# Values on 37-row groups in one run per half, with softmax, norm and routing set between the steps of the heads

**Profile.** One profiled execution on the slowest core, in us unless ns is written; L12 is line 12 of the kernel. 1 busy time (PEld: TensorE's weight loads), 2 busy tenths in 40 slices (PEclk: granted clock), 3 DMA queues, 4 the chain that ended last, 5 costly groups with the idle time before them and its releaser, 6 DMA issues.

```text
span 335.3 us, 5973 instructions
## 1 busy us (share of the span) xinstructions
PE 276.6 (83%) x2392; PEld 172.4 (51%) x2392; DVE 146.2 (44%) x392; ACT 77.8 (23%) x151; POOL 75.5 (23%) x83
## 2 busy tenths in 40 slices
PE   0398989989999889989978889799877767789964
PEld 0398656746667655754548643544524314344432
DVE  4898979958995740474174210111101001210013
ACT  3536574232133345223300120110101010010100
POOL 6050358866994220002000240000000000000000
PEclk9999999999999999979995999999999779999999
DMA  7999700000000069951051058999999999999953
GB/s 204 380 332 407 308 3 0 2 0 4 2 0 2 2 212 412 410 220 26 5 208 50 5 181 301 385 398 401 383 403 394 408 388 388 352 401 408 407 232 109
DMA packets 20679, 76.53 MB, mean 228 GB/s; under 512 B 1904, under 2 KB 2832, under 8 KB 20400
## 3 DMA queue, kind: packets, MB, share of 16 engines
q1 hardware_dynamic: 19248, 75.75, 59.9%
q10 hardware_dynamic: 1408, 0.47, 0.6%
HBM read 74.83 MB, written 0.92 MB: 226 GB/s over the span
## 4 chain that ended last, share of the span: by engine, by line
PE 31%; DVE 22%; DMA 22%; SPq 11%; ACT 5%; issue 4%; ACTq 2%; POOL 0%; DVEq 0%; POOLq 0%
DMA w_ring<-in_w 20%; PE bank L833 5%; PE bank L824 4%; PE bank L773 4%; SPq L276 3%; SPq L263 3%; PE bank L695 3%; PE bank L1097 3%; DMA tab<-in_tables 3%; DVE w_ring L1245 3%; SPq L273 3%; PE bank L847 2%; SPq L268 2%; ACTq L1504 2%; PE bank L1071 1%
## 5 line engine op out<-in xcount | busy, mean ns | idle before, releaser
L695 PEld LDWEIGHTS bank<-tab 128*128 128x128 f32 x354 | 46.3, 211 | 12.1 <-issue 11.0
L695 PE MATMUL bank<-tab 128*128 128x128 f32 x354 | 49.5, 299 | 2.4 <-DVE small L1176 1.7
L1476 DVE COPY r_p<-bank 128x512 f32<-128x512 f32 x16 | 11.1, 691 | 77.5 <-PE bank L1088 77.5
L1071 PE MATMUL bank<-w_ring,r_av 128*32 128x512 f32 x256 | 31.6, 624 | 9.3 <-DMA w_ring<-in_w 9.2
L1097 PE MATMUL bank<-w_ring,r_p 128*32 128x256 f32 x512 | 31.6, 395 | 7.1 <-DMA w_ring<-in_w 6.7
L678 ACT ACTIVATE r_p<-bank 128x512 f32<-128x512 f32 x16 | 9.1, 596 | 112.7 <-PE bank L1071 112.7
L1097 PEld LDWEIGHTS bank<-w_ring,r_p 128*32 128x32 f32 x512 | 16.8, 112 | 20.4 <-issue 11.6
L1071 PEld LDWEIGHTS bank<-w_ring,r_av 128*32 128x32 f32 x256 | 7.4, 112 | 30.2 <-issue 18.6
L1245 DVE TENSOR_TENSOR w_ring<-bank,tab 128x296 f32<-128x296 f32 x48 | 20.1, 457 | 5.8 <-PE bank L773 5.5
L773 PE MATMUL bank<-w_ring 128*64 128x296 f32 x128 | 19.4, 423 | 2.3 <-ACT ckv_dup L497 1.3
L833 PE MATMUL bank<-r_ot,r_av 128*128 128x296 f32 x64 | 19.7, 435 | 1.6 <-ACT r_ot L543 1.5
(11 more groups left out here) (160 smaller groups left out, 396.0 us busy)
## 6 DMA issues: line engine op xcount, KB each, us to landing
w_ring<-in_w SPq DMA_DIRECT2D x27, 2048.0 KB, 17.1
w_ring<-in_w SPq DMA_DIRECT2D x4, 1536.0 KB, 28.9
w_ring<-in_x SPq DMA_DIRECT2D x4, 672.0 KB, 11.0
w_ring<-in_w SPq DMA_DIRECT2D x4, 512.0 KB, 10.7
r_z<-in_w SPq DMA_DIRECT2D x1, 2048.0 KB, 8.4
w_ring<-in_wup SPq DMA_DIRECT2D x1, 1536.0 KB, 12.6
r_av<-in_wvo SPq DMA_DIRECT2D x1, 1536.0 KB, 19.6
out<-resid SPq DMA_DIRECT2D x4, 224.0 KB, 2.5
```

The source lines that it names most:

```text
L695: mm(bank[b][:, 0:128], ident[:, :], ident[:, :], start=True, stop=True)
L1071: last = mm(bank[n][32 * j:32 * j + 32, :], stage[:, g, c, j, :], w1_ring[:, GE * g + j, c * HID + n * 512:c * HID + (n + 1) * 512], start ...
L1476: v.tensor_copy(hT[:, 4 * k:4 * k + 4, :].rearrange("p k n -> p (k n)"), bank[2][:, :]).then_inc(s_the, 1)
```

**Timings so far.**

| what | value |
|---|---|
| measured time, median of 3 | 335.52 us |
| profiled execution, its own time | 337.07 us |
| its span in the profile | 335.3 us |
| TensorE matmul busy | 276.6 us (83%) |
| VectorE busy | 146.2 us (44%) |
| ScalarE busy | 77.8 us (23%) |
| GpSimd busy | 75.5 us (23%) |
| mean granted TensorE clock | 0.972 of full |

**Reference program.**

```python
# attention: 16 heads of 64, latents of 128
c_q = h @ w_down_q.T;  c_kv = h @ w_down_kv.T
q = rope((c_q @ w_up_q.T)...);  k = rope((c_kv @ w_up_k.T)...);  v = (c_kv @ w_up_v.T)...
attn = softmax(einsum('bhqd,bhkd->bhqk', q, k) * scale)
out = einsum('bhqk,bhkd->bhqd', attn, v) ... @ w_out.T + residual
# experts, on layernorm(h)
probs = softmax(einsum('bsd,ed->bse', x, gate_w) + gate_b, axis=-2)
vals, idx = top_k(probs over tokens, 8)
merged = einsum('bked,bke->bed', tokens[idx], vals)
o = gelu([merged, 1] @ w1[e]) ;  o = [o, 1] @ w2[e]
out = zeros.at[idx].add(o * vals)
```

**Change tried.** The two padded copies of the latents become one tile, and `values` slices rows 0 to 36 or 64 to 100 of both operands, so that each matmul contracts 37 rows. All eight images of a half run one after the other. Scores, and the turning of the probabilities, of tiles 5 to 7 stand between pairs of heads. The second half's values precede all of turn_back; the first half's norm, logits, routing and merge stand between or under the second half's heads. The number of warming matmuls around the second half's routing changes.

```diff
--- before.py
+++ after.py
@@ -77,12 +77,11 @@
         resid = sb("resid", [128, NT, D])
         ckv_dup = sb("ckv_dup", [128, B * ROWS])
         r_lo = sb("r_lo", [128, 2 * HB * 128])
-        ckv_hi = sb("ckv_hi", [128, HB, 128])
+        ckv_both = sb("ckv_both", [128, HB, 128])
         r_p = sb("r_p", [128, 2048])
         r_pt = sb("r_pt", [128, NM * HN])
         r_z = sb("r_z", [128, 2 * NM * HN])
         r_ot = sb("r_ot", [128, 2 * HN])
-        ckv_lo = r_lo[:, 0:HB * 128].rearrange("p (a n) -> p a n", a=HB)
         r_ao = r_lo[:, HB * 128:2 * HB * 128].rearrange("p (c n) -> p c n", c=2)
         tab = sb("tab", [128, TABLES])
         ident = tab[:, 0:128]
@@ -137,7 +136,7 @@
         merged = r_lo[:, 0:HB * 128].rearrange("p (q n) -> p q n", q=4)
         mT = r_pt[:, 0:2048].rearrange("p (c e b) -> p c e b", c=2, e=E)
 
-        hi_flat = ckv_hi[:, :, :].rearrange("p a n -> p (a n)")
+        hi_flat = ckv_both[:, :, :].rearrange("p a n -> p (a n)")
         pm_e = hi_flat[:, 0:B * S].rearrange("p (b s) -> p b s", b=B)
         sel_sb = hi_flat[:, B * S:B * S + 128]
         last_sel = [hi_flat[:, B * S + 128 * (k + 1):B * S + 128 * (k + 2)] for k in range(2)]
@@ -350,8 +349,6 @@
             pool.wait_ge(s_rz, 1)
             pool.memset(ones, 1.0).then_inc(s_pool0, 1)
             pool.memset(ckv_dup[:, :], 0.0).then_inc(s_pool0, 1)
-            pool.memset(ckv_lo[:, :, :], 0.0).then_inc(s_pool0, 1)
-            pool.memset(ckv_hi[:, :, :], 0.0).then_inc(s_pool0, 1)
 
             def zero_k(half):
                 pool.wait_ge(s_xq, NT if half else 1)
@@ -499,14 +496,12 @@
                                    ACT.Copy).then_inc(s_ce, 1)
 
             def ckv_out(half):
-                act.wait_ge(s_pool0, 4)
                 if half:
                     act.wait_ge(s_zz, B)
                 for g in range(2):
                     act.wait_ge(s_ct, 2 * half + g + 1)
-                    src = bank[4 + g][:, :].rearrange("p (b n) -> p b n", b=4)
-                    act.activation(ckv_lo[0:S, 4 * g:4 * g + 4, :], src[0:S, :, :], ACT.Copy).then_inc(s_cte, 1)
-                    act.activation(ckv_hi[64:64 + S, 4 * g:4 * g + 4, :], src[64:64 + S, :, :], ACT.Copy).then_inc(s_cte, 1)
+                    act.activation(ckv_both[0:ROWS, 4 * g:4 * g + 4, :].rearrange("p b n -> p (b n)"),
+                                   bank[4 + g][0:ROWS, :], ACT.Copy).then_inc(s_cte, 1)
 
             def exps(t):
                 act.wait_ge(s_sub, 2 * t + 2)
@@ -597,32 +592,30 @@
             exps(3)
             probs_out(2)
             probs_out(3)
-            z_even_out(0, 0)
+            for b in range(4):
+                z_even_out(0, b)
             exps(4)
-            z_even_out(0, 1)
-            z_even_out(0, 2)
+            for b in range(4, HB):
+                z_even_out(0, b)
+            heads_out(0, 0)
             exps(5)
-            for b in range(3, 6):
-                z_even_out(0, b)
+            heads_out(0, 1)
             probs_out(4)
+            heads_out(0, 2)
             exps(6)
-            z_even_out(0, 6)
-            z_even_out(0, 7)
+            heads_out(0, 3)
             probs_out(5)
+            heads_out(0, 4)
             exps(7)
-            heads_out(0, 0)
-            heads_out(0, 1)
+            heads_out(0, 5)
             probs_out(6)
-            for m in range(2, 5):
-                heads_out(0, m)
+            ckv_out(1)
+            heads_out(0, 6)
+            heads_out(0, 7)
             probs_out(7)
-            ckv_out(1)
-            for m in range(5, NM):
-                heads_out(0, m)
             attn_out(0)
             for b in range(HB):
                 z_even_out(1, b)
-            hn2_turned_out(0)
             def pm_turned_out(half):
                 act.wait_ge(s_pmt, half + 1)
                 act.activation(pmT[half][0:ROWS, :, :].rearrange("p q n -> p (q n)"), bank[(4, 7)[half]][0:ROWS, 0:256],
@@ -643,23 +636,25 @@
             def merged_turned_out(half):
                 act.wait_ge(s_mt, half + 1)
                 act.wait_ge(s_pool1, 2)
+                if half == 0:
+                    act.activation(mT[:, 0, :, 0:HB].rearrange("p e b -> p b e"),
+                                   bank[4][:, 0:256].rearrange("p (b e) -> p b e", b=HB), ACT.Copy).then_inc(s_mte, 1)
                 act.activation(mT[:, 1, :, HB * half:HB * (half + 1)].rearrange("p e b -> p b e"),
                                bank[5][:, 0:256].rearrange("p (b e) -> p b e", b=HB), ACT.Copy).then_inc(s_mte, 1)
 
-            heads_out(1, 0)
-            heads_out(1, 1)
+            for m in range(4):
+                heads_out(1, m)
+            hn2_turned_out(0)
+            heads_out(1, 4)
+            heads_out(1, 5)
             router_exps(0)
-            heads_out(1, 2)
-            heads_out(1, 3)
+            heads_out(1, 6)
             pm_turned_out(0)
             pm_by_expert(0)
-            heads_out(1, 4)
+            heads_out(1, 7)
             merged_out(0)
-            heads_out(1, 5)
-            heads_out(1, 6)
+            attn_out(1)
             merged_turned_out(0)
-            heads_out(1, 7)
-            attn_out(1)
             hn2_turned_out(1)
             router_exps(1)
             pm_turned_out(1)
@@ -727,7 +722,7 @@
                 if t == 0:
                     pe.wait_ge(s_xte, 4)
                 if t == 4:
-                    pe.wait_ge(s_cte, 4)
+                    pe.wait_ge(s_cte, 2)
                 for c in range(2):
                     last = tr(bank[4 + c][:, (t % 4) * 128:(t % 4) * 128 + ROWS], z[0:ROWS, t, c * 128:(c + 1) * 128],
                               ident[0:ROWS, 0:ROWS])
@@ -811,17 +806,18 @@
 
                 if b == 0:
                     pe.wait_ge(s_pte, 8 * (half + 1))
-                    pe.wait_ge(s_cte, 4 * (half + 1))
+                    pe.wait_ge(s_cte, 2 * (half + 1))
                     if half == 0:
                         pe.wait_ge(s_prod, 8 * NM)
                     else:
                         pe.wait_ge(s_ooe, NM)
                 if b == 1 and half:
                     pe.wait_ge(s_ote, 2)
-                for par, ck in enumerate((ckv_lo, ckv_hi)):
+                for par in range(2):
+                    rows = slice(64 * par, 64 * par + S)
                     if b >= 2:
                         pe.wait_ge((s_ze0, s_ze1)[par], half * HB + b - 1)
-                    mm(bank[par + 2 * (b % 2)][:, 0:HN], ck[0:ROWS, b, :], pT[0:ROWS, :, b * S:(b + 1) * S],
+                    mm(bank[par + 2 * (b % 2)][:, 0:HN], ckv_both[rows, b, :], pT[rows, :, b * S:(b + 1) * S],
                        start=True, stop=True).then_inc(s_zz, 1)
 
             def combine(half, m):
@@ -834,7 +830,7 @@
                               start=(m == 0), stop=(m == NM - 1))
                 last.then_inc(s_otm, 1)
 
-            def heads(half, m):
+            def heads(half, m, between=None):
                 n = half * NM + m
                 if m == 0:
                     pe.wait_ge(s_ze0, HB * (half + 1))
@@ -849,6 +845,8 @@
                 last.then_inc(s_oo, 1)
                 if m >= 1:
                     combine(half, m - 1)
+                if between:
+                    between(0)
                 if m == NM - 1:
                     combine(half, m)
 
@@ -871,7 +869,7 @@
             def turn_hn2(t):
                 pe.wait_ge(s_hn2, t + 1)
                 if t == 0:
-                    pe.wait_ge(s_cte, 8)
+                    pe.wait_ge(s_cte, 4)
                 if t == 4:
                     pe.wait_ge(s_h1, NT)
                 for c in range(2):
@@ -944,37 +942,28 @@
             keep_warm(9, 7)
             scores(4)
             turn_probs(3)
-            for b in range(3):
+            for b in range(HB):
                 values(0, b)
             scores(5)
-            for b in range(3, 6):
-                values(0, b)
+            heads(0, 0)
+            heads(0, 1)
             turn_probs(4)
             scores(6)
-            values(0, 6)
-            values(0, 7)
+            heads(0, 2)
+            heads(0, 3)
             turn_probs(5)
             scores(7)
-            heads(0, 0)
-            heads(0, 1)
+            heads(0, 4)
+            heads(0, 5)
             turn_probs(6)
-            for m in range(2, 5):
-                heads(0, m)
+            turn_ckv(1)
+            heads(0, 6)
+            heads(0, 7)
             turn_probs(7)
-            turn_ckv(1)
-            for m in range(5, NM):
-                heads(0, m)
-            values(1, 0)
-            turn_back(0)
-            turn_back(1)
-            values(1, 1)
-            turn_back(2)
-            turn_back(3)
-            for b in range(2, HB):
+            for b in range(HB):
                 values(1, b)
             for t in range(4):
-                turn_hn2(t)
-            logits(0)
+                turn_back(t)
             def turn_pm(half):
```

(50 more changed lines are left out.)

**Predicted.** Weight stream bounds from the first expert group, a serial path before it. Gains of 6, 3 to 4 and 3 us, less 2, start experts 10 us earlier; less slip, 335.5 - 9.7 = 325.8 us, 8 in 10 between 322.0 and 330.5.

**After the run.** Run time went down by 3.4%.

The changed kernel takes 324.93 us (median of 4, 322.61 to 325.94) against 335.6 us before. The ratio is 0.9656, 95% interval [0.9587, 0.9725]: 10.7 us less by the medians. The profiled executions differ by a little more, in span 335.3 and 322.7 us: the one before took 337.07 us, 1.5 us more than its median, the one after 324.44 us.

What follows compares the result with a forecast made beforehand.

Steps and rivals of the forecast that it cites:

- Everything before the first expert group is serial, and the end follows it one for one: Before 191.92 us: a serial path through TensorE and short DVE and ACT chains; the end moves with the expert start.
- The loads released by the last scores: Loads ahead of the expert groups: start some 2 us later, but end near 150 us, long before their use.
- Values on two row groups cost about 0.6 us an image instead of 1.0, 6 us in all: Values of both halves: the two parities overlap on separate row groups, saving 0.4 us times 16 images, 6 us.
- The second half's norm moved out from between its values brings 3 to 4 us: Second half's values: norm behind the copies and under the heads removes half-clock time and about 2 us of waits.
- The exposed softmax and copies and the ACT queue give 2 us back: Loss: 0.5 us softmax and 1 us copies exposed, four DMA issues ahead of the last head's copy; together 2 us.
- The first half's new order was given a cost and no gain: Forecast counted half a microsecond of softmax as newly exposed, and named no gain from the first half's new order.
- The second half's turn_back: Second half's turn_back, at 169.18 us before, was to come some 7.5 us earlier.
- The warming run overran the routing, 3 us: Behind the second logits: warming takes 7.16 us, routing 4.1 in the first half; twelve instead of twenty, gap filled, bring 3 us.
- The rival in which row groups do not overlap and the clock stays at half through the heads, 341 us: Values and second half's heads: shape switches also drain; some 11 us more, about 341 us; chance of slower 0.03.

**Why the prediction held, and the step that failed.**

The prediction was 325.8 us (322.0 to 330.5), and the time is 324.93 us. The main cause is that the serial path ahead of the expert groups became shorter, above all by values on two row groups side by side (4.96 us) and by the new order of the work (4.24 us): the first expert group starts at 179.12 us instead of 191.92 us, and the weight stream behind it takes 143.6 us, as before (143.4). The stretches of the profiled pair are those from the first half's values to the second half's, from there to the second half's turn_back, and from there to the first expert group. The 12.66 us saved in them divide so, by stretches of other runs at a full clock:

| part | us | from |
|---|---|---|
| row groups, at full clock | 4.96 | first two stretches: new order with padded values, 58.58, less the changed kernel, 53.62 |
| order, first half | 2.65 | 32.83 before, 30.18 with new order and padded values, both at full clock |
| order, second half | 1.59 | 29.99 in the old order, 28.40 in the new, both with padded values at full clock |
| number of warming matmuls, at full clock | 0.75 | last stretch: 20.15 with the old number in the changed kernel, 19.40 with the new |
| falls of the clock gone from the profile | 1.65 + 2.59 | second stretch, 31.64 less 29.99; last stretch, 22.74 less 20.15 |
| a new fall of the clock | -1.53 | first stretch, 28.13 and 29.66, two profiles of the changed kernel |

At full clock the parts add up to 9.95 us; the other 2.71 us are the clock's, and differ from one execution to the next. That the forecast came so near is in part luck. It had no gain in the first half, which brought 2.65 us; it had 6 us for the row groups and 3 us for the warming, which at full clock brought 4.96 and 0.75 us.

**Everything before the first expert group is serial, and the end follows it one for one: right.** 12.8 us earlier at that start gave 12.6 us at the end in the profiled pair. By the medians it is 10.7 us; the profiled execution before had itself taken 1.5 us more than the median of its kernel. The loads released by the last scores, forecast to start 2 us later and end near 150 us, started some 4 us later and ended near 151 us, without harm.

**Values on two row groups cost about 0.6 us an image instead of 1.0, 6 us in all: the mechanism right, the size a little off.** Measured 0.67 us an image, and 4.96 us for both halves with their surroundings. That the groups run side by side, which the trace before could not show, was shown by putting both parities on rows 0 to 36 (the odd heads' values are left out, and the even ones computed in their place): at full clock an image then took 1.08 us, twelve instructions 3.25 us against 3.27 us over 101 rows. The Trainium skill, "TensorEngine Tiling (Array Packing)", Key Properties, says that different tiles of the array can load and multiply in parallel; the 0.67 against 1.08 us agree. What the prediction did not have: with short values the clock fell where it did not with padded ones. In four of five profiles with 37-row values the grant stood at 0.50 from 112 to 114 us, in none of the four with 101-row values. With padded values in the new order the kernel took 328.39 us, only some 3.5 us more than the changed one; that the changed one loses 1.53 us in some executions to such a fall fits this difference.

**The second half's norm moved out from between its values brings 3 to 4 us: right in the profile, but made of two parts.** The waits for copies behind the norm were real (1.7 us). With the norm put back between padded values, the stretch took 30.64 instead of 28.40 us at full clock, 2.24 us, and the kernel 331.3 instead of 328.39 us (1.6 us more in the spans of the two profiles). The whole change of order brought 1.59 us there, and the fall of the clock that was gone another 1.65 us: 3.24 us. The half clock that the prediction took for a consequence of that order is not bound to it: the kernel with the norm put back, and the kernel before with nothing but the new warming, both in the old order here, ran this stretch at full clock.

**The exposed softmax and copies and the ACT queue give 2 us back: too much.** The four DMA issues on ACT do stand ahead of the last head's copy. TensorE had the last head's matmuls and the merge to run meanwhile, and waited 0.52 us. Ahead of the second half's values the wait for the last probabilities is also 0.52 us. In the second stretch the new order, the place of the norm aside, costs 0.65 us (30.64 less 29.99).

**The first half's new order was given a cost and no gain: this step failed.** The prediction had "Half a microsecond of softmax" newly exposed at its end, ahead of the second half's values, and no gain ahead of that. In fact that stretch fell from 32.83 to 30.18 us with padded values. Before, values waited 0.9 us for a copy queued behind exponentials, and combine 1.5 us for one queued behind the last tile's exponentials. With all values in one run and scores set between pairs of heads, both waits are gone: the four heads of 1.8 us each between a tile's scores and the turning of its probabilities cover the softmax chain, and the trace of the changed kernel has no wait of TensorE from the last six instructions of values to the end of the last turning. The longer of the two waits, in TensorE's timeline before:

```profile
121.89 1.26 PE L833 MATMUL bank<-r_ot,r_av 128*128 128x296 f32 x4 [1.47 <-ACT r_ot L543]
```

The second half's turn_back came 9.5 us earlier, not the 7.5 us predicted; without these 2.65 us it would have been 6.8 us. So the missed gain made good for the smaller gain of the row groups and for the new fall of the clock.

**The warming run overran the routing, 3 us: 3.34 us in the profile, the overrun right, the share of the count too large.** In the profile before, the routed probabilities were ready at 182.05 us and TensorE took them at 185.51 us, 3.5 us later. With the old 6 and 20 put back in the changed kernel, the overrun was 1.0 us and the last stretch grew by 0.75 us only, since the clock stayed full and forty instructions took 4.73 us, not 7.16. The other 2.59 us came with the clock: in the profile before, the grant was 0.57 between 176 and 184 us. TensorE had been busy for 0.64 and 0.96 of the 2.00 us in the two windows from 174 to 178 us, before the grant of 0.50. The new warming fills such gaps, but whether that holds the clock up is not shown: the kernel before with the new warming alone ran at 1.00 there, and so did the changed kernel with the old warming.

**The rival in which row groups do not overlap and the clock stays at half through the heads, 341 us: not here, but near.** The kernel before with nothing but the row groups came to 336.28 us, ratio 1.0003 [0.996, 1.0046]: in its profile the clock stood at half from some 112 to 122 us and from 146 to 156 us, and the waits of values for their own copies grew from 2.57 to 4.25 us. In the new order the same row groups are worth some 3.5 us by the medians. That they pay there because all eight images stand in one run, without waits between them, is likely and not shown by itself. Of a price for switching between array shapes nothing shows: eight 37-row instructions between scores and a wait took 1.27 us there, 0.64 us an image.

**What to carry to other kernels.**

Contractions that were zero-padded to share rows can be run on two row groups side by side, each into a bank of its own. Measure it together with the order: here it paid with all of them in one run (some 3.5 us) and not in short runs with waits between (ratio 1.0003), and the granted clock has to be looked at in both. Set the steps of a latency-bound chain between matmuls that are long enough to cover it, and put copies that TensorE needs ahead of statistics in the same queue. Before a stretch is compared between two profiles, compare its granted clock: here 1.5 to 2.6 us of a stretch came and went with it.

**What the runs showed of the hardware.**

The clock can fall while TensorE is busy without a pause. With 37-row matmuls on one row group, TensorE was busy for 2.00 of each 2.00 us from 110 to 116 us, and the grant was 0.50, the 1.2 GHz level. The padded 101-row values, just as busy from 104.6 to 112.7 us, kept 1.00 throughout. The Trainium skill, "TensorE: Matmul & The Clock Gate", What's actually happening, says that the gate goes by how busy the engine has recently been. By busy time alone these two runs should not differ, so the measurement decides. The two differ in the rows that a matmul uses, 37 against 101; more was not tried. Over all profiles the grant stood at 0.50 from 112 to 114 us in four of five with 37-row values and in none of four with 101-row values; why the two go together is open.

The fall is not fixed by the program. Two profiles of the changed kernel had the same order and nearly the same start of values (104.57 and 104.78 us); from 112 to 114 us the first was granted 0.50 and the second 1.00. The first (start:end, length, busy time and count of PE, PEld, DVE, ACT and POOL, granted clock, DMA share, GB/s):

```profile
110.00:112.00 2.00, 2.00 (x32) 1.49 (x30) 1.18 (x4) 0.42 (x1) 0.59 (x1) 0.84 0.00 0
112.00:114.00 2.00, 2.00 (x20) 1.21 (x16) 1.62 (x4) 0.28 (x1) 0.00 (x0) 0.50 0.00 0
114.00:116.00 2.00, 2.00 (x11) 1.14 (x8) 1.02 (x2) 1.13 (x3) 0.03 (x1) 0.81 0.03 8
```

The second:

```profile
110.00:112.00 2.00, 2.00 (x34) 1.48 (x36) 1.29 (x4) 0.43 (x2) 0.80 (x1) 1.00 0.00 0
112.00:114.00 2.00, 1.98 (x21) 1.13 (x18) 1.63 (x4) 0.69 (x2) 0.00 (x0) 1.00 0.00 0
114.00:116.00 2.00, 2.00 (x35) 1.76 (x35) 1.02 (x2) 1.46 (x4) 0.32 (x1) 1.00 0.04 8
```

A matmul over 37 rows alone in the array is no faster than one over 101: twelve take 3.25 us against 3.27 us. The Trainium skill, "TensorE: Matmul & The Clock Gate", Why this matters for your kernels, says the same of 32 rows against 128: the gain is in the tiles' concurrency. The trace agrees.
